# Handling the last expert, the last pair and the final fold of a mixture-of-experts kernel image by image

## The edit

Only the end of the last block changes. The last expert's SiLU and product are done in two operations, one for each image. The last pair is projected image by image into two banks. VectorE weighs it image by image and adds the previous pair's `xo` to it, into `sil[:, 0]`. TensorE folds `acc` for both images first, into one bank for each image, and then the summed buffer, image by image; the separate folding of the two `xo` is gone. The last residual addition is done image by image. The first image's store stays with SyncE, the second image's is issued by ScalarE.

```diff
--- before.py
+++ after.py
@@ -136,6 +136,8 @@
         bank = [pb(f"bank{i}") for i in range(8)]
         h1_bank, h2_bank, o_bank, fold_bank, dT_bank = bank[0:2], [bank[3], bank[2]], bank[4:6], bank[6], bank[7]
 
+        o_last_bank = [bank[5], bank[7]]
+        fold_last_bank = [bank[6], bank[0]]
         zT_bank = [bank[1], bank[7], bank[7], bank[7]]
         lg_bank = [bank[5], bank[6], bank[6], bank[6]]
 
@@ -219,6 +221,12 @@
         hid_ok = sem("hid_ok")
 
         o_ready = sem("o_ready")
+        o_last_ready = sem("o_last_ready")
+        sil_last_ok = sem("sil_last_ok")
+        hid_last_ok = sem("hid_last_ok")
+        sum_ok = sem("sum_ok")
+        fold_last_ready = sem("fold_last_ready")
+        t3_last_ok = sem("t3_last_ok")
         xo_ok = sem("xo_ok")
         acc_ok = sem("acc_ok")
 
@@ -364,8 +372,11 @@
             sp.dma_start(w3_sb[:, :, :], w3.rearrange("e h c -> h e c")).then_inc(w3_in, 16)
 
             def store(b):
-                sp.wait_ge(t3_ok, b + 1)
-                for i in range(IPB):
+                if b < BLOCKS - 1:
+                    sp.wait_ge(t3_ok, b + 1)
+                for i in range(IPB if b < BLOCKS - 1 else 1):
+                    if b == BLOCKS - 1:
+                        sp.wait_ge(t3_last_ok, 1)
                     sp.dma_start(out_view[:, IPB * b + i],
                                  t3[:, b % 2, JT * i:JT * i + JT, :]).then_inc(stored[b % 2], 16)
 
@@ -518,9 +529,16 @@
 
                 if nth(b, e) > 2:
                     act.wait_ge(hid_ok, nth(b, e - 2))
+                if (b, e) == (BLOCKS - 1, E - 1):
+                    for i in range(IPB):
+                        nc.scalar.activation(sil[:, e % 2, img(i)], h1_bank[e % 2][:, img(i)],
+                                             ACT.Silu).then_inc(sil_last_ok, 1)
+                    return
                 nc.scalar.activation(sil[:, e % 2, :], h1_bank[e % 2][:], ACT.Silu).then_inc(sil_ok, 1)
 
             walk(attend, expert, lambda b, p: None, lambda b: None)
+            act.wait_ge(t3_last_ok, IPB)
+            act.dma_start(out_view[:, IMAGES - 1], t3[:, (BLOCKS - 1) % 2, JT:T, :]).then_inc(stored[(BLOCKS - 1) % 2], 16)
 
         @block.vector
         def _(dve):
@@ -733,6 +751,14 @@
                     nc.vector.tensor_tensor(disp[:, ts], disp[:, ts], hot[:, 1, ts], ALU.add).then_inc(disp_ok, 1)
 
             def hidden(b, e):
+                if (b, e) == (BLOCKS - 1, E - 1):
+                    dve.wait_ge(h2_ready, nth(b, e))
+                    dve.wait_ge(o_ready, pth(b, (e - HIDS) // 2))
+                    for i in range(IPB):
+                        dve.wait_ge(sil_last_ok, i + 1)
+                        nc.vector.tensor_tensor(hid[:, e % HIDS, img(i)], sil[:, e % 2, img(i)],
+                                                h2_bank[e % 2][:, img(i)], ALU.mult).then_inc(hid_last_ok, 1)
+                    return
                 dve.wait_ge(sil_ok, nth(b, e))
                 dve.wait_ge(h2_ready, nth(b, e))
 
@@ -743,8 +769,23 @@
                 nc.vector.tensor_tensor(hid[:, e % HIDS, :], sil[:, e % 2, :], h2_bank[e % 2][:],
                                         ALU.mult).then_inc(hid_ok, 1)
 
+            def weigh_last():
+
+                sum67 = sil[:, 0]
+                for i in range(IPB):
+                    dve.wait_ge(o_last_ready, i + 1)
+                    did(nc.vector.tensor_tensor(sum67[:, img(i)], o_last_bank[i][:, img(i)],
+                                                dd[:, (BLOCKS - 1) % 2, PAIRS - 1, img(i)], ALU.mult), "last", i)
+                    dve.wait_ge(xo_ok, pth(BLOCKS - 1, PAIRS - 2))
+                    after("last", i)
+                    nc.vector.tensor_tensor(sum67[:, img(i)], sum67[:, img(i)], xo[:, (PAIRS - 2) % 2, img(i)],
+                                            ALU.add).then_inc(sum_ok, 1)
+
             def weigh(b, p):
 
+                if (b, p) == (BLOCKS - 1, PAIRS - 1):
+                    weigh_last()
+                    return
                 dve.wait_ge(o_ready, pth(b, p))
                 if p % 2 == 0:
                     dve.wait_ge(dd_in[b % 2][p // 2], 32 * (b // 2 + 1))
@@ -761,7 +802,19 @@
                     dst = xo[:, p % 2, :]
                 nc.vector.tensor_tensor(dst, o_bank[p % 2][:], dd[:, b % 2, p, :], ALU.mult).then_inc(xo_ok, 1)
 
+            def finish_last():
+                b = BLOCKS - 1
+                dve.wait_ge(stored[b % 2], 16 * IPB * (b // 2))
+                for i in range(IPB):
+                    js = slice(JT * i, JT * i + JT)
+                    dve.wait_ge(fold_last_ready, i + 1)
+                    nc.vector.tensor_tensor(t3[:, b % 2, js], by_tile(fold_last_bank[i][:])[:, js, 0:C],
+                                            t2[:, b, js], ALU.add).then_inc(t3_last_ok, 1)
+
             def finish(b):
+                if b == BLOCKS - 1:
+                    finish_last()
+                    return
                 dve.wait_ge(fold_ready, b + 1)
                 if b >= 2:
 
@@ -912,6 +965,21 @@
                     nc.tensor.transpose(dT_bank[0:T * E, 0:P], disp[:, tiles(b), :].rearrange("p t e -> p (t e)"),
                                         ident[:]).then_inc(dT_ready, 1)
 
+            def pair_out_last():
+
+                b, p = BLOCKS - 1, PAIRS - 1
+                pe.wait_ge(dT_ok, BLOCKS)
+                for i in range(IPB):
+                    for k in range(2):
+                        e = 2 * p + k
+                        if k == 0:
+                            pe.wait_ge(hid_ok, nth(b, e))
+                        else:
+                            pe.wait_ge(hid_last_ok, i + 1)
+                        last = mm(o_last_bank[i][HALF * k:HALF * k + HALF, img(i)], w3_sb[:, e, :],
+                                  hid[:, e % HIDS, img(i)], True, True)
+                    last.then_inc(o_last_ready, 1)
+
             def pair_out(b, p):
 
 
@@ -922,6 +990,9 @@
                     pe.wait_ge(lg_ok, 1)
                 if pth(b, p) > 2:
                     pe.wait_ge(xo_ok, pth(b, p - 2))
+                if (b, p) == (BLOCKS - 1, PAIRS - 1):
+                    pair_out_last()
+                    return
                 for k in range(2):
                     e = 2 * p + k
                     pe.wait_ge(hid_ok, nth(b, e))
@@ -945,6 +1016,21 @@
                     mm(dst[e % 2][:], w12_hi[:, e, c0:c0 + H], zs[:, b, :], True, False)
                     mm(dst[e % 2][:], w12_lo[:, e, c0:c0 + H], zs[:, b, :], False, True).then_inc(ready, 1)
 
+            def finish_last():
+
+                b = BLOCKS - 1
+                pe.wait_ge(acc_ok, ath(b, PAIRS - 3))
+                pe.wait_ge(sil_ok, nth(b, E - 2))
+                for i in range(IPB):
+                    for t in range(JT * i, JT * i + JT):
+                        mm(fold_last_bank[i][:, t * P:t * P + C], acc[:, b % 2, col(t)], fold[:], t == JT * i, False)
+                for i in range(IPB):
+                    pe.wait_ge(sum_ok, i + 1)
+                    for t in range(JT * i, JT * i + JT):
+                        last = mm(fold_last_bank[i][:, t * P:t * P + C], sil[:, 0, col(t)], fold[:],
+                                  False, t == JT * i + JT - 1)
+                    last.then_inc(fold_last_ready, 1)
+
             def finish(b):
 
                 if b < 2:
@@ -954,15 +1040,13 @@
 
                     pe.wait_ge(t3_ok, b)
 
-                rest = (PAIRS - 2, PAIRS - 1) if b == BLOCKS - 1 else ()
-                pe.wait_ge(acc_ok, ath(b, PAIRS - 1 - len(rest)))
-                for k, src in enumerate([acc[:, b % 2]] + [xo[:, p % 2] for p in rest]):
-                    if k:
-                        pe.wait_ge(xo_ok, pth(b, rest[k - 1]))
-                    for t in range(T):
-
-                        last = mm(fold_bank[:, t * P:t * P + C], src[:, col(t)], fold[:], k == 0 and t == 0,
-                                  k == len(rest) and t == T - 1)
+                if b == BLOCKS - 1:
+                    finish_last()
+                    return
+                pe.wait_ge(acc_ok, ath(b, PAIRS - 1))
+                for t in range(T):
+
+                    last = mm(fold_bank[:, t * P:t * P + C], acc[:, b % 2, col(t)], fold[:], t == 0, t == T - 1)
                 last.then_inc(fold_ready, 1)
 
             walk(attend, expert, pair_out, finish)
```

## The program it belongs to

```python
def _L1_ffn_ref(x, gate_w, gate_b, w1, w2, w3):          # x: (8, 256, 64) after layer norm
    logits = jnp.einsum('bsd,de->bse', x, gate_w) + gate_b
    probs = jax.nn.softmax(logits, axis=-1)
    top_probs, top_idx = jax.lax.top_k(probs, 2)
    top_probs = top_probs / jnp.sum(top_probs, axis=-1, keepdims=True)
    dispatch = jnp.sum(jax.nn.one_hot(top_idx, n_experts, dtype=x.dtype) * top_probs[..., None], axis=-2)
    h1 = jnp.einsum('bsd,edh->bseh', x, w1)
    h2 = jnp.einsum('bsd,edh->bseh', x, w2)
    hidden = jax.nn.silu(h1) * h2
    expert_out = jnp.einsum('bseh,eho->bseo', hidden, w3)
    return jnp.einsum('bseo,bse->bso', expert_out, dispatch)
...
    t = t + _L1_attn_ref(_ln_t(t))
    t = t + _L1_ffn_ref(_ln_t(t), ...)
```

## The kernel as it stood

| what | value |
|---|---|
| median of 3 runs | 159.47 us (159.35 to 160.53) |
| profiled execution, its own time | 159.31 us |
| its span in the trace | 157.5 us |
| granted TensorE clock, mean share of full | 0.986 |
| busy: PE (TensorE matmul) | 145.3 us, 92% |
| busy: DVE (VectorE) | 120.6 us, 77% |
| busy: ACT (ScalarE) | 71.0 us, 45% |
| busy: POOL (GpSimd) | 57.5 us, 37% |

### One profiled run, no edit

The page is one execution under the profiler, slowest core; times in us unless marked ns, Lnnn a source line. Parts: engine busy times, 40 slices in busy tenths (PEclk is TensorE's granted clock), DMA queues, the critical chain, the costliest instruction groups (busy, mean ns, idle before and its releaser), DMA issues.

```text
span 157.5 us, 2429 instructions
## 1 busy us (share of the span) xinstructions
PE 145.3 (92%) x752; PEld 95.7 (61%) x752; DVE 120.6 (77%) x372; ACT 71.0 (45%) x124; POOL 57.5 (37%) x55
## 2 busy tenths in 40 slices
PE   2689868999978999999999999999999999999992
PEld 1367746879956784744746747557566466474462
DVE  6575899398874989999998898896698585575651
ACT  3636957363556654434544238244243354253300
POOL 4000598022530500067268056335053533233630
PEclk9978999999999999999999999999999999999998
DMA  2236670000000004970039900994000029930001
GB/s 69 69 102 198 197 170 6 0 0 0 4 0 0 0 10 140 233 165 1 0 110 228 203 6 12 245 226 91 0 4 0 2 71 225 232 84 4 2 0 33
DMA packets 14354, 12.39 MB, mean 79 GB/s; under 512 B 3844, under 2 KB 10244, under 8 KB 14340
## 3 DMA queue, kind: packets, MB, share of 16 engines
q1 hardware_dynamic: 14180, 12.22, 32.2%
q10 hardware_dynamic: 160, 0.00, 0.1%
HBM read 11.56 MB, written 0.66 MB: 78 GB/s over the span
## 4 chain that ended last, share of the span: by engine, by line
PE 85%; DVE 7%; SPq 2%; ACT 2%; issue 1%; DMA 1%
PE bank L777 82%; DVE neg_max L628 3%; SPq L335 1%; DMA bias_row<-in_L_conv_bg_dram 1%; DVE ks L607 1%; SPq L341 1%; PE bank L885 1%; DVE zs L686 1%; PE bank L859 1%; PE bank L794 1%; ACT zs L506 0%; DVE v_sb L622 0%; SPq L346 0%; ACT probs L501 0%; DVE xs L588 0%
## 5 line engine op out<-in xcount | busy, mean ns | idle before, releaser
L521 ACT ACTIVATE sil<-bank 128x512 f32<-128x512 f32 x64 | 38.2, 599 | 49.7 <-PE bank L777 49.6
L743 DVE TENSOR_TENSOR probs<-sil,bank 128x512 f32<-128x512 f32 x64 | 43.2, 682 | 15.5 <-ACT sil L521 15.2
L439 POOL TENSOR_TENSOR acc<-acc,xo 128x512 f32<-128x512 f32 x26 | 33.7, 1295 | 56.7 <-DVE xo L762 56.3
L777 PE MATMUL bank<-zs,w_hi 128*128 128x512 f32 x128 | 54.0, 422 | 0.0
L777 PE MATMUL bank<-zs,w_lo 128*128 128x512 f32 x128 | 50.5, 395 | 0.0
L777 PEld LDWEIGHTS bank<-zs,w_hi 128*128 128x128 f32 x128 | 24.2, 189 | 17.8 <-issue 10.5
L777 PE MATMUL bank<-probs,w_sb 128*64 128x512 f32 x128 | 31.4, 605 | 0.0
L777 PEld LDWEIGHTS bank<-zs,w_lo 128*128 128x128 f32 x128 | 24.1, 189 | 4.0
L762 DVE TENSOR_TENSOR xo<-bank,dd 128x512 f32<-128x512 f32 x28 | 19.2, 684 | 1.4 <-PE bank L777 1.4
L777 PEld LDWEIGHTS bank<-probs,w_sb 128*64 128x64 f32 x128 | 7.9, 136 | 15.2 <-issue 12.7
L419 POOL TENSOR_TENSOR w_lo<-dd,w_hi 128x1024 fp32r<-128x1024 f32 x4 | 9.4, 2381 | 15.2 <-ACT w_hi L481 15.2
(11 more groups left out here) (111 smaller groups left out, 169.6 us busy)
## 6 DMA issues: line engine op xcount, KB each, us to landing
dd<-dispatch_rows SPq DMA_DIRECT2D x32, 256.0 KB, 5.7
dd<-in_L_ffn_w_dram SPq DMA_DIRECT2D x16, 128.0 KB, 3.0
x_sb<-in_x_dram SPq DMA_DIRECT2D x4, 128.0 KB, 2.4
w_sb<-in_L_ffn_w_dram SPq DMA_DIRECT2D x1, 512.0 KB, 4.8
out_dram<-t SPq DMA_DIRECT2D x8, 64.0 KB, 3.9
dispatch_rows<-dT SPq DMA_DIRECT2D x4, 32.0 KB
wo_aug<-in_L_conv_Wo_dram SPq DMA_DIRECT2D x2, 2.0 KB
wo_aug<-in_L_conv_bo_dram SPq DMA_DIRECT2D x2, 0.2 KB
```

Source lines behind the costliest of these rows:

```text
L439: nc.gpsimd.tensor_tensor(acc[:, b % 2], acc[:, b % 2], xo[:, p % 2, :], ALU.add).then_inc(acc_ok, 1)
L521: nc.scalar.activation(sil[:, e % 2, :], h1_bank[e % 2][:], ACT.Silu).then_inc(sil_ok, 1)
L743: nc.vector.tensor_tensor(hid[:, e % HIDS, :], sil[:, e % 2, :], h2_bank[e % 2][:], ALU.mult).then_inc(hid_ok, 1)
L777: return nc.tensor.matmul(out_, lhsT, rhs, start=start, stop=stop)
```

## On the chip

The kernel now needs 0.88% less time.

The changed kernel takes 158.36 us (median, 157.78 to 159.04) where the kernel before takes 159.87 us (159.35 to 160.53), each over eight runs. The ratio is 0.9912, 95% interval [0.9888, 0.9935]: by the ratio about 1.4 us, or 0.9%, faster.

A forecast was written before the change was run, and what follows sets the result against it. The prediction took the last eight microseconds, a chain through VectorE, TensorE and a store, as what the change acts on. Last store issued at 154.1 us, not 155.46: 159.47 - 1.36 = 158.1 us, range 157.5 to 158.8.

The forecast's parts named there:

- the last store's issue: End of the kernel: last store issued at 154.1 us and not at 155.46, 1.36 us less.
- the second sum: VectorE's add for the second image, after multiply, add, multiply: ready at 153.05 us, about when TensorE has folded the first.
- the folding at 153.74: TensorE's folding of the second image's sum, ahead of the last addition: to end near 153.7 us.
- the folding of `acc`: TensorE, first of the last foldings: stays where it is, from 151.67 us to near 152.56 in both kernels.
- VectorE's four operations: Multiply, add, multiply, add of 256 elements on the last two pairs: 0.42 us each, ending at 151.7, 152.2, 152.55, 153.0.
- acc's folding holds TensorE: End of the last block: acc's folding occupies TensorE anyway, so splitting activation and product gains little beyond the 1.36 us.
- the addition of 128 elements: Last residual addition on VectorE, for one image: put at 0.3 us, ending at 154.05 us.
- The feared way back: Last store from ScalarE's queue lands in 3.9 us, not 1.6: 2.3 us back, 160.4 us; slower was given 0.04.

## Looking back

### Why the prediction was right

**The cause of the gain.** The end of the kernel is a chain: last product, projection, weighing, folding, final addition, store. Two parts of the change shorten it together. The work goes image by image, and VectorE adds the last two pairs, so that TensorE folds eight tiles and not twelve; image by image, this addition runs while TensorE folds something else. From the first matmul of the last expert to the issue of the last store it takes 6.75 us and not 8.11. With the sum taken out again and the images kept it takes 7.37 us, and the kernel is at a ratio of 0.9966 (interval 0.9939 to 0.9992) and not 0.9912 (0.9888 to 0.9935) to the one before. So image by image saves 0.74 us without any sum: the second store no longer stands behind the first (0.40), the folding starts sooner (0.21), and the last final addition is half as long (0.13). The sum alone, without images, takes 7.91 us and moves the time not at all (1.000, interval 0.9977 to 1.0023): the addition of 512 elements then stands between weighing and folding (0.69 us, with TensorE's loads idle for 0.61 us). The two alone save 0.74 and 0.20 us at the last issue, together 1.36 us: 0.42 us come only from the overlap of the two.

**The sum of the prediction.** It set the last store's issue at 154.1 us instead of 155.46 (155.45 by the trace) and forecast 1.36 us less: 158.1 us. At the last issue the traces show 1.36 us less, at the end of the span 1.44 (both ends known to 0.1), and the measured ratio makes 159.87 x 0.0088 = 1.41 us. The median of 158.36 us lies in the range of 157.5 to 158.8, and the outcome, within 1%, was the one given 0.60. Over eight runs the kernel before is at 159.87 us, and not at the 159.47 of three runs that the forecast started from; these 0.40 us cover the 0.26 us between forecast and median. Step by step, with 0.74 us taken off to compare with the trace before, the second sum ended at 153.02 us (forecast 153.05), the folding at 153.74 (153.7) and the last store was issued at 154.09 (154.1). That the saving agrees to the hundredth is luck, as steps ahead of it missed by up to 0.13 us: the folding of `acc` was to end at 152.56 and ended at 152.43.

**VectorE's four operations.** The prediction took multiply, add, multiply, add of 256 elements at 0.42 us each, partly overlapping, and expected the second sum about when TensorE had folded the first. The trace of the changed kernel has 0.41, 0.42, 0.42 and 0.43 us, and TensorE idle 0.20 us for the second sum. A multiply starts 0.35 us after the addition ahead of it (152.46, 152.81). The Trainium skill, Vector Engine (DVE) Microarchitecture Reference, section 5.2, gives 1.0417 ns a column plus about 75 ns an instruction after overlap; an estimate from it is 0.34 us for 256 columns, and the trace agrees.

**A step that missed: acc's folding holds TensorE.** The prediction said that the folding of `acc` begins and ends as before and holds TensorE, so that splitting SiLU and product gains little. The folding begins 4.12 us after the last expert's first matmul and not 4.33. Where the product is made whole, TensorE waits 0.22 us for it in the midst of the projection ahead of the folding; with the product in halves this wait is gone. Nor does the folding of `acc` hold the end: in the changed kernel the chain that ended last runs through VectorE's weighings and sums, and TensorE waits for the second sum (0.20 us). So the split counts as far as it starts VectorE sooner. With SiLU and product whole again the first weighing started at 4.03 us and not at 3.86, and the last store's issue came 0.17 us later, just as much. "Little" was the right size, but the reason was not. In the time of the kernel these 0.17 us could not be seen (ratio 0.9899 with them whole, interval 0.9857 to 0.9941).

**The final addition and the stores.** The prediction put the addition of 128 elements at 0.3 us; it took 0.29. Without naming it as a term, its sum also held the 0.43 us that the second store spent between the final addition's end (155.02) and its issue (155.45), behind the first on SyncE; in the changed kernel that gap is 0.04. It is not ScalarE that took it away: with both stores back on SyncE the last issue came at the same 6.75 us and the ratio was 0.9901. The two final additions start 0.64 us apart and an issue takes 0.33, so SyncE is free again. The other way round, ScalarE's store alone put into the kernel before brought the issue 0.38 us forward and the end of the span only 0.16, since the two transfers then run at the same time: one store alone moved up to 292 GB/s in the kernel before, the two together 307 at most. The Trainium skill, DMA: Bandwidth & Descriptors, section "Issuing engines are not separate DMA queues", says that DMAs started by different engines run on the same 16 DMA engines and interleave, and that a second issuing engine saves only the time to initiate; these runs agree, and show that more than half of even this time is lost where the transfers meet.

**The feared way back.** The prediction priced a slow landing of ScalarE's store, 3.9 us instead of 1.6, at 160.4 us. It landed in 1.6 us. The 3.9 was a median over two kinds of stores of the kernel before: the four of the first two blocks, issued from 102.15 and 132.87 us beside loads of dispatch rows, took 6.2 and 6.6 us by the median of each pair, the four of the last two blocks 1.6 us. At the end no other transfer runs.

### What to carry to other kernels

At the end of a kernel, moving an addition from TensorE's accumulation to VectorE pays if VectorE can do it while TensorE has other work: cut into pieces it gave 0.6 us here, in one piece 0.2. When the last results come in pieces further apart than one issue takes, a second issuing engine was worth nothing here (0.64 against 0.33 us); when they come together, more than half of the earlier issue was lost in the shared transfer (0.38 us earlier, 0.16 kept). Read a change of one per cent from a mark that the change does not touch, because the spans of two single executions can differ by half of it for other reasons.

### What was not expected of the hardware

The two profiled executions differ by 0.74 us ahead of the change, and this comes from early matmuls that are the same in both kernels. TensorE from 8 us on, before and then after:

```profile
8.49 0.42 PE L777 MATMUL bank<-ones,bias_st 128*64 128x512 f32 x1 [2.03 <-DVE bias_st L583]
...
9.21 0.40 PE L777 MATMUL bank<-ones,bias_st 128*64 128x512 f32 x1
...
13.19 0.52 PE L777 MATMUL bank<-ones,bias_st 128*64 128x512 f32 x1
```

```profile
8.50 0.66 PE L830 MATMUL bank<-ones,bias_st 128*64 128x512 f32 x1 [1.96 <-DVE bias_st L601]
...
9.81 0.63 PE L830 MATMUL bank<-ones,bias_st 128*64 128x512 f32 x1
...
13.93 0.48 PE L830 MATMUL bank<-ones,bias_st 128*64 128x512 f32 x1
```

Between the first two rows of each stand two more matmuls, so there are three from start to start. They take 0.72 us in the one, 0.24 each, and 1.31 us in the other, 0.44 each: the pace of 2.4 GHz and that of 1.2. In both, TensorE had been idle for about 2 us just before. Why one begins at full pace and the other does not is not shown.

These three matmuls are not the whole delay, since the kernel before falls to the lower pace as well, only later. Its trace records a granted clock of 0.50 from 9.88 to 13.30 us, and there its 512-column matmuls follow one another at 0.43 us too. The view by stretches shows the granted clock in the column behind POOL (before, then after):

```profile
12.00:13.00 1.00, 1.00 (x5) 0.61 (x4) 0.75 (x1) 0.32 (x2) 0.00 (x0) 0.50 0.74 221
```

```profile
12.00:13.00 1.00, 1.00 (x4) 0.81 (x3) 0.64 (x1) 0.39 (x1) 0.00 (x0) 1.00 0.73 215
```

The 1.00 of the changed kernel is not a measured clock. The first clock record in its trace begins at 13.46 us; ahead of it there is none, and the view puts 1.00 for what is not recorded, while the matmuls go at 0.43 us. So a mean granted clock of 1.000 against 0.986 does not mean a faster start here, and the pace of like matmuls is the safer reading. The Trainium skill, TensorE: Matmul & The Clock Gate, section "Seeing it yourself", warns that the clock events in a trace have been seen to be unreliable; in these traces they are incomplete, and where one stands in the first 14 us it agrees with the pace.

How long the low pace lasts decides the delay. In six executions, all but that of the kernel before, the matmuls are slow from 8.5 us until about the first clock record, which says 1.00:

| kernel | first clock record, us | last expert's first matmul, us |
|---|---|---|
| before with the sum alone | 11.86 | 147.39 |
| before with ScalarE's store | 11.89 | 147.36 |
| changed, both stores from SyncE | 12.12 | 147.48 |
| changed, product whole | 12.26 | 147.53 |
| changed, without the sum | 12.95 | 147.87 |
| changed | 13.46 | 148.08 |

From 11.89 to 13.46 us are 1.57 us more of the low pace, and the last expert begins 0.72 us later: about half, as work at half the clock would have it. The delay stands at GpSimd's first split of the expert weights already, which starts at 17.65 us in the kernel before, 17.64 with ScalarE's store and 18.37 in the changed kernel. The kernel before, whose low pace lay later but lasted about as long as in the first two rows, has its mark within 0.05 us of theirs. Each row is one execution, so it is not shown whether the kernel has a part in it; the times of one and the same kernel spread by over 1 us as well (157.78 to 159.04 us for the changed one).
